# A three-block decoder layer on eight cores: the attention bias comes as one row, and the order of the first tile's work is changed

## The chip, the cores and the metric

The kernel runs on all 8 NeuronCores of one Trainium2 chip. Each core works on 8 of 64 sequences, shares nothing with the others and is not waited for by them, but all start together and read their inputs from the chip's memory at the same time. The metric is the device time of the slowest core in microseconds (us). TensorE's clock has two levels, 1.2 and 2.4 GHz; the profile gives what was granted as a share of the upper one (1.00 or 0.50; a value between is a mean over a stretch).

## The reference, cut to what matters

```python
# x: (64, 64, 256), c = ctx: (64, 64, 256)
# 1. "attention": with 64 tokens every position is global, so every score is masked
#    to -1e9, the softmax is uniform, and each token gets the mean of the values
v   = x @ Wv ;  out = mean(v over the 64 tokens, repeated per head) @ Wo + bo
x   = layernorm(x + out)
# 2. cross attention over channels: 8 heads of 8 channels, sequence axis is the 256
q, k, v = Wq@x + bq, Wk@c + bk, Wv@c + bv ;  q = rotary(q) ; k = rotary(k)
x   = layernorm(x + Wo @ (softmax(q k^T / sqrt(8)) v) + bo)
# 3. feed-forward with ternary weights and 8-bit activations
h   = layernorm(gelu(silu(bitlinear(x, w1, b1)))) ;  x = layernorm(x + bitlinear(h, w2, b2))
```

## The kernel before, in words

A core holds its 512 tokens as four tiles of 128 partitions by 256 (two sequences to a tile). Everything is written out by hand: each engine has its own list of instructions, run in the order of that list, and semaphores stand between the lists. There is no scheduler, so the order of the calls at the end of each engine's block is the order on the chip.

The program has three stages. In the **first** all inputs are loaded by one queue (SyncE's), in this order: tile 0 of x, the value half of the attention weights, tile 0 of ctx, the q/k weights, the output half of the attention weights, `bo_attn`, the rotary tables, the v/o weights, tiles 1 to 3 of ctx, tiles 1 to 3 of x, w1. TensorE makes the token means (`means`, L633; group 0 is tile 0, group 1 the other three), the mean values (`mean_values`, L646), their projection (`attend_mean`, L657), and the keys, values and queries (`project_k` L666, `project_v` L673, `project_q` L680). Between them stand `warm_up` matmuls (L624) whose result nobody reads. GpSimd adds the bias of the first block to x (`add_bo`, L330); VectorE adds the attention to that (`first_sum`, L1012), makes the layer norm (`first_statistics`, then the power -1/2 on GpSimd at L396, then `first_norm`, L1020, which writes `tokens`), rotates keys and queries (L1025, L1027), and keys and queries are split into two fp16 parts. SyncE's queue copies these parts into the stacks from which the scores are multiplied (`k_stack`, `q_stack`, L292). ScalarE moves what TensorE made out of PSUM (`keep_v` L478, `keep_k` L471, `keep_means` L483, `keep_mean_values` L491) and sums |w1| in two halves (`sum_abs`, L514).

The **second** stage is the cross attention: per tile 4 sets of score matmuls (L707), 8 exponentials on ScalarE (L498, 32 over all four tiles) and the weighted sums (L724). TensorE enters it when `keep_v(3)` is done, the stacks of tile 0 are there and two tiles of `x1` are made. Inside it TensorE also waits for numbers from VectorE (`sum_bounds` L687, and `wild`, a check of how large scores can be). Ahead of tile 3's stacks the same queue loads 9 rows of b1, then b2, ln_g and ln_b spread over 128 partitions (512 KB each of the last two). The **third** stage is the feed-forward part and the last layer norm, and stores.

In tile 0 the order on VectorE before is: `keep_means`, `keep_mean_values`, rotation of the keys, sum and split of the keys, `first_sum(0)`, statistics, largest key, norm, rotation of tile 1's keys, rotation of tile 0's queries. `bo_attn` is loaded by one DMA as 128 copies of the row.

## Time and profile before

| | before |
|---|---|
| device time, median of 2 runs | 120.42 us (119.55 to 121.3) |
| the profiled execution's own time | 119.55 us |
| its span on the slowest core (core 4) | 117.8 us |
| spans of the eight cores | 109.9 to 117.8 us |
| mean granted clock, core 4 | 0.809 (cores 0.809 to 0.904) |
| busy on core 4: TensorE, VectorE, ScalarE, GpSimd | 75%, 62%, 61%, 44% of the span |

The span runs from the first to the last instruction of a core; 1.75 us of the profiled execution lie outside it. The cores do the same work on other data, so the 7.9 us between their spans come from waits and from TensorE's clock. No engine is busy all the time: in the attention stage ScalarE is near its limit, ahead of it TensorE is.

### The profile page before, as it was taken

To read this page: it belongs to the slowest core of one execution; us is meant where nothing else is said; L and a number is where in the kernel's file an instruction comes from. 1 tells how busy PE (TensorE), PEld (TensorE's weight loads), DVE (VectorE), ACT (ScalarE), POOL (GpSimd) and SP (SyncE) were. 2 spreads that over 40 slices of the span, in tenths; PEclk is the share of its full clock that TensorE was granted. 3 is DMA by queue.
4 is the path that set the end of the run, shared out by engine and by line. 5 is a ranking of instruction groups with operands and counts; after the bars stand their busy time and mean duration, and the time that the engine had idled before them with its cause. 6 is when DMAs were issued, how large, how long until landed. Compare 5 with 4: busy or idle time off the path is not lost. (4 is left out here: it accounts for less than half of the span.)

```text
span 117.8 us, 2115 instructions; the slowest of 8 cores (109.9 to 117.8 us)
## 1 busy us (share of the span) xinstructions
PE 88.7 (75%) x704; PEld 55.7 (47%) x704; DVE 73.3 (62%) x218; ACT 72.1 (61%) x108; POOL 51.5 (44%) x107
## 2 busy tenths in 40 slices
PE   5986999987699788888269999987959620396900
PEld 5974788863244445354025343543822510285700
DVE  1016876467958722087605785287959576999881
ACT  0000812749698997979438299549980999949400
POOL 6009396016486368024500083027687128860150
PEclk9999955899959999999955579999655695558985
DMA  2899931365032211499900000000000000000024
GB/s 75 209 208 348 326 107 43 90 181 230 22 90 69 69 28 6 22 25 190 347 4 6 0 0 0 6 0 3 0 0 0 0 0 0 0 0 0 0 55 140
DMA packets 8797, 8.53 MB, mean 72 GB/s; under 512 B 2256, under 2 KB 7504, under 8 KB 8528
## 3 DMA queue, kind: packets, MB, share of 16 engines
q1 hardware_dynamic: 8784, 8.36, 27.9%
q8 instruction: 8, 0.13, 0.6%
q14 instruction: 5, 0.04, 0.2%
HBM read 5.72 MB, written 0.52 MB: 53 GB/s over the span
## 5 line engine op out<-in xcount | busy, mean ns | idle before, releaser
L498 ACT ACTIVATE probs<-score 128x1024 f32<-128x1024 f32 x32 | 31.3, 1038 | 8.2 <-PE score L707 8.1
L724 PE MATMUL pv<-probs,v_cols 128*32 128x256 f32 x256 | 20.2, 440 | 2.5 <-ACT probs L498 1.6
L624 PE MATMUL score<-ones_mean 128*128 128x128 f32 x56 | 12.7, 393 | 1.4 <-DVE mean_block L1259 1.4
L624 PEld LDWEIGHTS score<-ones_mean 128*128 128x128 f32 x56 | 11.6, 295 | 2.2 <-DVE mean_block L1259 1.4
L724 PEld LDWEIGHTS pv<-probs,v_cols 128*32 128x32 f32 x256 | 7.6, 121 | 10.5 <-issue 4.9
L707 PE MATMUL score<-q_stack,k_stack 32*128 32x256 f16 x128 | 7.5, 297 | 4.0 <-DMA q_stack<-q_parts 3.3
L396 POOL TENSOR_TENSOR rstd<-var,minus_half 128x1 f32<-128x1 f32 x8 | 4.6, 570 | 12.8 <-DVE var L1007 12.8
L478 ACT ACT_TABLE_LOAD x1 | 1.3, 1283 | 12.1 <-POOL v_cols L424 12.1
L356 POOL TENSOR_SCALAR u_parts<-u_col 128x3 bf16<-128x3 f32 x4 | 1.1, 285 | 16.3 <-DVE u_col L1171 16.3
L816 PE MATMUL misc<-ternary,shared 128*128 128x256 f16 x16 | 2.9, 345 | 5.4 <-ACT shared L548 5.4
L522 ACT ACTIVATE w_raw<-score,scale 128x1024 f32<-128x1024 f32 x4 | 4.5, 1116 | 3.5 <-PE score L789 3.4
L400 POOL TENSOR_TENSOR rstd<-var,minus_half 128x2 f32<-128x2 f32 x4 | 2.8, 704 | 8.4 <-DVE var L1148 8.4
L707 PEld LDWEIGHTS score<-q_stack,k_stack 32*128 32x128 f16 x128 | 2.2, 94 | 8.9 <-DMA k_stack<-k_parts 3.7
L330 POOL TENSOR_TENSOR x_s<-x_s,bo_attn_s 128x256 f32<-128x256 f32 x4 | 3.2, 809 | 6.9 <-DMA bo_attn_s<-bo_attn 6.4
L680 PE MATMUL misc<-tokens,qk_w_s 128*128 128x256 f32 x16 | 6.0, 514 | 0.1
L789 PE MATMUL score<-ternary,xq_t 128*128 128x512 f16 x16 | 5.9, 454 | 0.0
L737 PE MATMUL misc<-vo_w_s,o_raw 128*128 128x72 f32 x32 | 5.3, 317 | 0.5 <-DVE y L1140 0.3
L1197 DVE SCALAR_TENSOR_TENSOR w_raw<-hz,rstdh,ln_b_s 128x1024 f32<-128x1024 f32 x4 | 5.1, 1274 | 0.7 <-POOL rstdh L396 0.7
L737 PEld LDWEIGHTS misc<-vo_w_s,o_raw 128*128 128x128 f32 x32 | 4.7, 225 | 1.8 <-ACT o_raw L504 0.8
L1189 DVE SCALAR_TENSOR_TENSOR hz<-w_raw,mean_h,ln_g_s 128x1024 f32<-128x1024 f32 x4 | 5.0, 1282 | 0.6 <-POOL mean_h L378 0.6
L1140 DVE SCALAR_TENSOR_TENSOR y<-misc,bo_col,tokens 128x256 f32<-128x256 f32 x4 | 1.9, 482 | 5.0 <-PE misc L749 5.0
L413 POOL TENSOR_SCALAR w_raw<-w_raw,w_inv 128x1024 f32<-128x1024 f32 x4 | 4.4, 1118 | 1.4 <-DVE w_step L1115 1.4
(168 smaller groups left out, 211.4 us busy)
## 6 DMA issues: line engine op xcount, KB each, us to landing
w_raw<-w1t SPq DMA_DIRECT2D x1, 1024.0 KB, 10.7
k_stack<-k_parts SPq DMA_DIRECT2D x16, 64.0 KB, 2.7
q_stack<-q_parts SPq DMA_DIRECT2D x16, 64.0 KB, 2.0
w_raw<-w2t SPq DMA_DIRECT2D x1, 1024.0 KB, 5.1
attn_w_s<-attn_w SPq DMA_DIRECT2D x2, 256.0 KB, 4.7
ln_g_s<-ln_g SPq DMA_DIRECT2D x1, 512.0 KB, 9.3
ln_b_s<-ln_b SPq DMA_DIRECT2D x1, 512.0 KB, 9.9
out<-x SPq DMA_DIRECT2D x4, 128.0 KB, 1.9
```

Of the source, the lines that this page charges most:

```text
L396: nc.gpsimd.tensor_tensor(rstd[:, t:t + 1], var[:, t:t + 1], minus_half[:, :], ALU.pow).then_inc(done, 1)
L413: nc.gpsimd.tensor_scalar(raw, raw, w_inv[:, i:i + 1], ROUND32, ALU.mult, ALU.add).then_inc(w_round, 1)
L498: nc.scalar.activation(probs[n % RING][:, :, :], score[n % SCORE_PAIRS][:, :, :], ACT.Exp, scale=SCALE).then_inc(exped, 1)
L522: nc.scalar.activation(hidden[t], pair[:, :, :].rearrange("p a n -> p (a n)"), ACT.Silu, scale=scale1[:, t:t + 1]).then_inc(silu_made, 1)
L624: nc.tensor.matmul(bank[:, 0:P], ones_mean[:, :], ones_mean[:, :], start=True, stop=True)
L680: last = nc.tensor.matmul(misc[:, DIM * i:DIM * i + DIM], w, tokens[t][:, :], start=True, stop=True)
L707: last = nc.tensor.matmul(bank, k_stack[t][rows, j, keys], q_stack[t][rows, j, :], start=True, stop=True)
L724: last = nc.tensor.matmul(pv[ROWS * i:ROWS * i + ROWS, j // 2, :], v_cols[t][:, half, QUAD * j + i, :], weights, start=(half == 0 and j % ...
L737: last = nc.tensor.matmul(misc[:, at:at + PAIRS // 2 * V_COLS], o_raw[b][:, P * half:P * half + P], used_rows, start=True, stop=True)
L789: last = nc.tensor.matmul(pair[:, half, :], xq_t[t][:, m, :], w1q[:, m, columns], start=False, stop=(m == 1))
L1189: nc.vector.scalar_tensor_tensor(hz[t % 2][:, :], hidden[t], mean_h[:, t:t + 1], ln_g_s[:, :], ALU.subtract, ALU.mult).then_inc(hz_made, 1)
L1197: nc.vector.scalar_tensor_tensor(hy[t], hz[t % 2][:, :], rstdh[:, t:t + 1], ln_b_s[:, :], ALU.mult, ALU.add).then_inc(hy_made, 1)
```

## The change

- `bo_attn` is loaded as one row (1 KB) onto one partition, and a new matmul multiplies a row of ones with it, which puts it on all 128 partitions of a PSUM bank; ScalarE copies it to `bo_attn_s`, and `add_bo(0)` waits for that copy instead of the DMA.
- On TensorE that matmul, with its wait for the row, stands behind `mean_values(0)` in place of one of two warm-ups; `attend_mean(0)` is put ahead of `project_k(0)`, and `project_q(0)` ahead of `means(1)`.
- On VectorE `first_sum(0)` and its statistics stand ahead of the keys' rotation; the sum and split of tile 0's keys go to GpSimd (`split_k(0)`, three instructions); `largest_k(0)` and `rotate_k(1)` are moved behind the queries.
- On GpSimd all four `zero_v` and the ones of v stand ahead of `add_bo(0)`.
- On ScalarE a dummy Exp at the start loads the table; `sum_abs(0, 1)` is put ahead of `keep_k(3)` and `keep_v(3)`.
- One more constant is made (`ones_row`), so counts of `const_made` go up by one.

```diff
-            sp.dma_start(bo_attn_s[:, :], bo_attn.partition_broadcast(P)).then_inc(bo_attn_loaded, 16)
+            sp.dma_start(bo_row[:, :], bo_attn.partition_broadcast(1)).then_inc(bo_attn_loaded, 16)
...
-                    pool.wait_ge(bo_attn_loaded, 16)
+                    pool.wait_ge(bo_attn_kept, 1)
...
-            zero_v(0)
-            zero_v(1)
-            add_bo(0)
-            zero_v(2)
-            zero_v(3)
+            for t in range(TILES):
+                zero_v(t)
...
+            add_bo(0)
             pool.wait_ge(const_made, 1)
             power(0, var1_made, var1, rstd1, rstd1_made)
+            split_k(0)
...
+            act.wait_ge(const_made, 8)
+            nc.scalar.activation(table_dump[:, :], minus_half[:, :], ACT.Exp)
+            act.wait_ge(bo_spread, 1)
+            nc.scalar.copy(bo_attn_s[:, :], score[2][:, 1, 0:DIM]).then_inc(bo_attn_kept, 1)
             keep_v(0)
...
             keep_v(2)
+            sum_abs(0, 1)
             keep_k(3)
             keep_v(3)
-            sum_abs(0, 1)
...
             mean_values(0)
-            warm_up(2, score[2][:, 0, :])
+            pe.wait_ge(bo_attn_loaded, 16)
+            nc.tensor.matmul(score[2][:, 1, 0:DIM], ones_row[:, :], bo_row[:, :], start=True, stop=True).then_inc(bo_spread, 1)
+            warm_up(1, score[2][:, 0, :])
+            attend_mean(0)
             project_k(0)
-            attend_mean(0)
...
             project_k(1)
+            project_q(0)
             means(1)
-            project_q(0)
...
-            rotate_k(0)
-            dve.wait_ge(k_turned, 1)
-            nc.vector.tensor_tensor(k_full[0][:, :], k_rot[0][0][:, :], k_rot[1][0][:, :], ALU.add).then_inc(k_summed, 1)
-            split(0, k_full, k_summed, k_parts, k_high, k_low)
             first_sum(0)
             first_statistics(0)
-            largest_k(0)
+            rotate_k(0)
             first_norm(0)
-            rotate_k(1)
             rotate_q(0)
             split(0, q, q_ready, q_parts, q_high, q_low)
+            largest_k(0)
             bound_rows(0)
+            rotate_k(1)
```

TensorE in the first stage, before, from `mean_values(0)` to `project_v(1)` (L624 warm-up, L646 mean values, L666 keys, L657 attend, L673 values, L633 means, L680 queries):

```order
L646 MATMUL misc<-mean_t,attn_w_s 128x2 x3
L624 MATMUL score<-ones_mean 128x128 x2
L666 MATMUL score<-ctx_s,qk_w_s 128x256 [waits qk_w_loaded,ctx_loaded0]
L666 MATMUL score<-ctx_s,qk_w_s 128x256
L657 MATMUL misc<-attn_w_s,vmean 128x256 [waits vmean_kept,attn_w_loaded1]
L657 MATMUL misc<-attn_w_s,vmean 128x256
L624 MATMUL score<-ones_mean 128x128
L673 MATMUL score<-vo_w_s,ctx_s 128x128 [waits vo_w_loaded]
...
L666 MATMUL score<-ctx_s,qk_w_s 128x256 [waits ctx_loaded1]
...
L633 MATMUL pv<-mean_block,x_s 128x2 [waits x_loaded1]
...
L680 MATMUL misc<-tokens,qk_w_s 128x256 [waits xn1_made]
```

And now (the same operations are L630, L652, L672, L663, L679, L639, L686; the new matmul is L933):

```order
L652 MATMUL misc<-mean_t,attn_w_s 128x2 x3
L933 MATMUL score<-bo_row,ones_row 128x256 [waits bo_attn_loaded]
L630 MATMUL score<-ones_mean 128x128
L663 MATMUL misc<-attn_w_s,vmean 128x256 [waits vmean_kept,attn_w_loaded1]
L663 MATMUL misc<-attn_w_s,vmean 128x256
L672 MATMUL score<-ctx_s,qk_w_s 128x256 [waits qk_w_loaded,ctx_loaded0]
...
L679 MATMUL score<-vo_w_s,ctx_s 128x128 [waits vo_w_loaded]
...
L672 MATMUL score<-ctx_s,qk_w_s 128x256 [waits ctx_loaded1]
...
L686 MATMUL misc<-tokens,qk_w_s 128x256 [waits xn1_made]
...
L639 MATMUL pv<-mean_block,x_s 128x2 [waits x_loaded1]
```

TensorE now waits for the bias row right behind the mean values, with nothing but that wait ahead of the attend and key matmuls of tile 0; the queries have changed places with the means.

VectorE now, from `keep_mean_values` to the rotation of tile 1's keys (L1020 is `first_sum`, L1033 and L1035 the rotations, L1028 `first_norm`, L1050 and L1073 the largest key and query):

```order
L1003 COPY vmean<-misc 128x128
L1020 TENSOR_TENSOR x<-misc,x_s 128x256 [waits attn_made,x_biased]
L1009 BN_STATS stats<-x 128x6 [waits x1_made]
L1011 BN_AGGR mv<-stats 128x2 [waits stats1_made]
L1015 TENSOR_SCALAR var<-mv 128x1 [waits mv1_made]
L1033 SCALAR_TENSOR_TENSOR k_rot<-score,qk_w_s,rope_s 128x256 [waits k_made,rope_loaded]
L1035 SCALAR_TENSOR_TENSOR k_rot<-score,qk_w_s,rope_s 128x256
L1028 TENSOR_SCALAR tokens<-x,mv,rstd 128x256 [waits rstd1_made]
L1033 SCALAR_TENSOR_TENSOR q_rot<-misc,qk_w_s,rope_s 128x256 [waits q_made]
...
L1050 TENSOR_REDUCE top_k<-k_full 128x1 [waits k_summed]
```

Before, five instructions (two rotations, the sum, two parts of the split) stood between the first and the second of these rows.

## Rows read from the trace of the kernel before

**Rows 1.** Spans and granted clock of the cores: span, mean granted TensorE clock.

```profile
core 1: 116.1 us, clock 0.866
...
core 3: 115.1 us, clock 0.838
core 4: 117.8 us, clock 0.809
...
core 6: 109.9 us, clock 0.902
```

**Rows 2.** Timeline (start, us, engine, line), TensorE: core 3, 4, 6; last row each first scores.

```profile
12.15 0.71 PE L673 MATMUL score<-vo_w_s,ctx_s 128*128 128x128 f32 x4 [2.56 <-DMA vo_w_s<-vo_w]
...
31.07 0.41 PE L707 MATMUL score<-q_stack,k_stack 32*128 32x256 f16 x8 [0.57 <-issue]
...
26.38 0.41 PE L707 MATMUL score<-q_stack,k_stack 32*128 32x256 f16 x8 [0.57 <-issue]
...
24.65 0.41 PE L707 MATMUL score<-q_stack,k_stack 32*128 32x256 f16 x8 [0.57 <-issue]
```

**Rows 3.** Waits of core 4, 24 to 75 us: total us, times, longest.

```profile
PE score L707 <- DMA q_stack<-q_parts: 3.3, 1, 3.3
```

**Rows 4.** Timeline of core 4, all engines; in brackets the idle time before.

```profile
5.42 0.95 PE L646 MATMUL misc<-mean_t,attn_w_s 128*128 128x2 f32 x8
...
8.18 1.13 PE L657 MATMUL misc<-attn_w_s,vmean 128*128 128x256 f32 x4 [0.31 <-DMA attn_w_s<-attn_w]
...
8.96 0.72 POOL L330 TENSOR_TENSOR x_s<-x_s,bo_attn_s 128x256 f32<-128x256 f32 x1 [6.37 <-DMA bo_attn_s<-bo_attn]
...
11.61 1.13 PE L666 MATMUL score<-ctx_s,qk_w_s 128*128 128x256 f32 x4 [0.36 <-DMA ctx_s<-ctx_in]
...
11.98 0.42 DVE L1012 TENSOR_TENSOR x<-misc,x_s 128x256 f32<-128x256 f32 x1
12.05 1.28 ACT L478 ACT_TABLE_LOAD   x1 [12.05 <-POOL v_cols L424]
...
12.86 1.50 PE L633 MATMUL pv<-mean_block,x_s 128*128 128x2 f32 x12
...
14.01 0.41 DVE L1020 TENSOR_SCALAR tokens<-x,mv,rstd 128x256 f32<-128x256 f32 x1 [0.23 <-POOL rstd L396]
...
14.48 1.83 PE L680 MATMUL misc<-tokens,qk_w_s 128*128 128x256 f32 x4
...
16.10 1.06 PE L673 MATMUL score<-vo_w_s,ctx_s 128*128 128x128 f32 x4
```

**Rows 5.** Timeline of TensorE on core 6.

```profile
8.78 1.91 PE L666 MATMUL score<-ctx_s,qk_w_s 128*128 128x256 f32 x4
...
13.66 1.03 PE L666 MATMUL score<-ctx_s,qk_w_s 128*128 128x256 f32 x4
14.53 1.40 PE L633 MATMUL pv<-mean_block,x_s 128*128 128x2 f32 x12
15.78 1.11 PE L680 MATMUL misc<-tokens,qk_w_s 128*128 128x256 f32 x4
16.73 0.61 PE L673 MATMUL score<-vo_w_s,ctx_s 128*128 128x128 f32 x4
```

**Rows 6.** Windows of core 3, then 4: busy us of each engine, PEclk, DMA.

```profile
10.00:11.00 1.00, 0.00 (x0) 0.00 (x0) 0.00 (x0) 0.00 (x0) 1.00 (x2) 1.00 0.83 279
...
13.00:14.00 1.00, 0.16 (x1) 0.00 (x0) 0.96 (x3) 0.91 (x1) 0.01 (x1) 0.50 1.00 364
...
15.00:16.00 1.00, 1.00 (x4) 0.82 (x3) 0.68 (x1) 0.00 (x0) 1.00 (x2) 0.50 0.65 193
```

**Rows 7.** Timeline of ScalarE on core 4.

```profile
26.17 1.07 ACT L514 ACTIVATE abs_dump<-w_raw 128x1024 f32<-128x1024 f32 x1
...
31.87 1.94 ACT L498 ACTIVATE probs<-score 128x1024 f32<-128x1024 f32 x2 [0.90 <-PE score L707]
```

**Rows 8.** Groups of ScalarE on core 4: busy us, mean ns, idle before.

```profile
L504 ACT COPY o_raw<-pv 128x256 f32<-128x256 f32 x8 | 3.0, 378 | 2.5 <-PE pv L724 1.8 <-PE misc L737 0.7
```

More of the change, by code:

```diff
@@ L85, in build @@
         eye16 = sb("eye16", [P, P], F16)
+        bo_row = sb("bo_row", [1, DIM])
+        ones_row = sb("ones_row", [1, P])
         bo_attn_s = sb("bo_attn_s", [P, DIM])
@@ L184, in build @@
         b1_split, b1_spread, u_split, eye_b16_made = (sem(n) for n in ("b1_split", "b1_spread", "u_split", "eye_b16_made"))
-        bo_kept, x_biased = sem("bo_kept"), sem("x_biased")
+        bo_spread, bo_attn_kept, bo_kept, x_biased = (
+            sem(n) for n in ("bo_spread", "bo_attn_kept", "bo_kept", "x_biased"))
         means_made, means_kept, vmean_made, vmean_kept, attn_made = (
@@ L546, in keep_hidden @@
                 if t == half == 0:
-                    act.wait_ge(const_made, 7)
+                    act.wait_ge(const_made, 8)
                 nc.scalar.activation(gq_t[t][:, KCH // 2 * half:KCH // 2 * half + KCH // 2, :].rearrange("p a b -> p (a b)"),
@@ L553, in quantise_hidden @@
                 act.wait_ge(mulh_made, t + 1)
-                act.wait_ge(const_made, 7)
+                act.wait_ge(const_made, 8)
                 nc.scalar.activation(gq[t], hy[t], ACT.Identity, scale=mulh[:, t:t + 1],
@@ L560, in keep_both @@
                 keep_hidden(t, 1)
+            act.wait_ge(const_made, 8)
+            nc.scalar.activation(table_dump[:, :], minus_half[:, :], ACT.Exp)
+            act.wait_ge(bo_spread, 1)
+            nc.scalar.copy(bo_attn_s[:, :], score[2][:, 1, 0:DIM]).then_inc(bo_attn_kept, 1)
             keep_v(0)
@@ L919, in general_out_of_line @@
                 nc.switch_bb("pe_ended", parent=pe_body)
-            pe.wait_ge(const_made, 7)
+            pe.wait_ge(const_made, 8)
             warm_up(6, score[2][:, 0, :])
@@ L1256, in _ @@
             nc.vector.memset(ones_mean[:, :], 1.0 / (INNER * DIM)).then_inc(const_made, 1)
-            dve.wait_ge(const_made, 5)
+            nc.vector.memset(ones_row[:, :], 1.0).then_inc(const_made, 1)
+            dve.wait_ge(const_made, 6)
             nc.vector.memset(mean_block[0:SEQ, 0:1], 1.0 / SEQ).then_inc(const_made, 1)
```

## The prediction

> **What bounds the kernel now.** I read the spans of the cores first. The slowest is core 4, 7.9 us behind core 6 with the same work, and the slower cores have no other work but a lower clock or more waiting [rows 1]. The chain of waits reaches back only to the feed-forward stage, which the change doesn't touch, so the place to look is where the attention starts. The timelines put the first score matmul at 26.38 us on core 4, at 24.65 us on core 6 and at 31.07 us on core 3 [rows 2]. From there to the end core 4 takes 91.4 us, core 6 85.3 and core 3 84.0 (span minus start). So a core's time is made of its start, which the change can move, and of what follows, which it cannot move directly. What follows is longest on core 4, because TensorE waits 3.3 us there for tile 3's stacks, which stand in the queue behind ln_g and ln_b [rows 3].
>
> What sets the start? On core 4 TensorE waits little from 12.86 us on: the means of tiles 1 to 3, queries 0, values 1 and so on up to `project_v(3)` run end to end, and the score follows them [rows 4, 2]. So the start moves with the moment at which TensorE begins `project_v(1)` (16.10 us on core 4), if the clock behind it is the same. On core 4 it takes 10.28 us from there to the first score, on core 6 7.92 us [rows 4, 5, 2]: core 4 was granted 0.50 at 15 to 16 us [rows 6], core 6 was not slowed.
>
> **The change on TensorE, step by step, on core 4.** What the new order needs first is the bias row. It is issued behind the output half of the attention weights, whose landing releases `attend_mean(0)` at 8.18 us; the 128 copies landed at 8.96 us, when GpSimd started [rows 4]. The trace shows no transfer of one row, so the bounds are 5.4 us (it is there before `mean_values(0)` begins, no wait at all) and 8.96 us (as late as before). I take 8.2 us, since it stands in the same queue right behind those weights.
>
> From 8.2 us, start to start, with full-clock durations. The spreading matmul is half of a key pair: the pair takes 0.87 us (13.66 to 14.53), so 0.43 [rows 5]. A warm-up is about 0.2 (three stand in this stretch). Attend and keys 0 are like key pairs, 0.87 each. Values take about 0.5 (their row has 0.61 us, pipelined with the next). That is 0.43 + 0.6 + 1.74 + 0.5 = 3.3, so keys 1 could start at 11.5 us. They need ctx, which landed at 11.61 us [rows 4], perhaps 0.3 us earlier now as 127 KB less are ahead of it. They end at 12.5 us.
>
> Queries 0 need `tokens`. The row is on all partitions at 8.2 + 0.55 for the matmul, + 0.38 for ScalarE's copy [rows 8], + 0.72 for GpSimd's add [rows 4], + 0.15 of signals = 10.0 us; attend ends at 9.9 us, so `first_sum(0)` starts at 10.0 us instead of 11.98. From first sum to norm it took 2.03 us before (11.98 to 14.01); now the two rotations (0.48 each) stand inside GpSimd's power and end at 12.25, so `tokens` are made at 12.65 us, 1.77 us earlier than at 14.42.
>
> Then queries 0 take 0.95 us (15.78 to 16.73) and the means 1.25 us (14.53 to 15.78) [rows 5], and x for them landed by 12.86. `project_v(1)` starts at 12.7 + 0.95 + 1.25 = 14.9 us instead of 16.10: **1.2 us earlier**. About 0.7 of this is that queries 0 now run ahead of the fall of the clock (1.83 us in [rows 4] against 1.11 in [rows 5]); the rest is TensorE's waits in the stretch from 11 to 14.5 us, which go. With the low bound of the row (5.4) the attend matmuls wait for their weights as before (8.18), so only the 0.43 + 0.2 us of the matmul and the warm-up are saved, and it is 1.6 to 1.8 us; with the high bound (8.96) all shifts by 0.75 and it is 0.45 us.
>
> **What costs nothing, and what covers it.** GpSimd takes over the sum and split of keys 0 (some 2 us there): the stack is needed at 26 us and it is free from 12 us, as the means that its next `add_bo` needs are ready only at 15 us. If that cover went, `first_sum(1)` would be late. GpSimd's zeroing moved ahead of `add_bo(0)` runs in the time in which it waited for the bias, 6.37 us before [rows 4]. The table load of 1.28 us stood at 12.05 us ahead of `keep_v(0)` [rows 4]; at the start it is free, but before it also delayed nobody but ScalarE, which TensorE next needed for the means at 14.4 us. `sum_abs(0, 1)` ahead of `keep_k(3)` fits in the time in which ScalarE waits for TensorE's keys 3. It stood directly ahead of the first exponential (26.17 us, some 1.05 us [rows 7]), so exponentials 1 to 4 come about 0.5 us earlier; but ScalarE then waits 0.90 us ahead of the fifth at 31.87 us [rows 7], for a bound that VectorE makes from tile 1's queries, and that is tied to TensorE's chain and not to ScalarE. So this 0.5 us is given back. On VectorE `rotate_k(1)` comes later, and is done by about 20 us, just ahead of `first_sum(1)`.
>
> Sum: 119.55 - 1.2 = 118.35 us for an execution like the profiled one. That one is the faster of two runs, whose median is 120.42; 120.42 - 1.2 = 119.2. I take 118.7.
>
> **A rule against this change.** On core 3 TensorE stood idle for 2.56 us up to 12.15 us [rows 2], and the clock was 0.50 from 13 us [rows 6]; its start was the latest [rows 2]. The change makes a new idle stretch from 6.4 us (end of the mean values) to 8.2 us, on every core, with only two-column matmuls ahead of it. The Trainium skill says the same in general (TensorE: Matmul & The Clock Gate, HAM oscillation): a pause of TensorE for data brings its clock down, and the work behind the pause runs slow. The trace agrees on core 3. By it the sum would come out as in the second rival.
>
> **The rivals.**
> - *Nothing comes of it, 119.9 us.* The start comes earlier on all cores, and the gain is lost at tile 3's stacks, where cores that read ln_g and ln_b at the same time disturb each other. For it: core 4 waited 3.3 us there [rows 3]. Against: these DMAs are issued by the same chain of work, so they move with the start. Chance 0.20. That the row lands late is in here too.
> - *Slower, 122.5 us.* The new pause at 6.4 to 8.2 us leaves TensorE at 0.50 for the work behind it. Half clock makes 1.91 of 1.03 to 1.11 us for a key pair [rows 5], so the 6.4 us of work from the row to `project_v(1)` take up to 11.5 us and end at 19.7 instead of 14.9: 4.8 us later than forecast, 3.6 later than before. It decides for slower as soon as more than 1.2 us are lost, that is when over 1.6 us of this work run at a factor of 1.75; it gives 2.4 us back if no second slow stretch follows (10.28 against 7.92). I price it at 3 us over the profiled time. Against: core 6 ran its first key pair at half clock before, too, and started earliest of all [rows 5, 2]. Chance 0.13.
> - *Much faster, 116.3 us.* From the row on TensorE has no pause, where before it had three, and the slow stretch from 15 us on goes: core 4 then needs 7.92 us instead of 10.28 behind `project_v(1)`. Gain 1.2 + 2.4 = 3.6 from 119.55, less some 0.3 for another core taking over as the slowest (core 1 has 116.1 us [rows 1]). Chance 0.17.
>
> **How the numbers follow.** The forecast (start earlier by 0.5 to 2 us on the slowest core) has 0.50, with 117.6 to 119.8 us. The range for 8 in 10 takes in most of the faster rival and nothing-comes-of-it, and the lower part of the slower one: 116.4 to 121.5 us. A measurement of this kernel can tell about 2% from no change: below 118.0 or above 122.8 us. Below 118.0 lie the faster rival (0.17) and about a quarter of the forecast (0.13): 0.30. Above 122.8 lies most of a half of the slower rival and a little scatter: 0.09. The rest, 0.61, is within 2%.
>
> **What would show each step.** The wait of the new matmul for the row should end at about 8.2 us, and `first_sum(0)` start at 10 us. `tokens` of tile 0 should be written by 12.7 us, and `project_v(1)` start near 15 us; the first score 1 to 2 us earlier than 26.38, and the fifth exponential by as much, with ScalarE's wait ahead of it grown by 0.5 us. If the clock is 0.50 between 8 and 12 us on cores that were at full speed, the slower rival is at work. If starts are early and the wait for tile 3's stacks has grown by the same, the first rival. The prediction is wrong if `project_v(1)` isn't earlier on the slowest cores, or if what follows the first score changes by more than its start.

## The result, and the profile after

| | before | after |
|---|---|---|
| device time, median | 119.46 us (12 runs, 117.33 to 122.65) | 117.8 us (13 runs, 113.83 to 120.83) |
| the profiled execution, its own time | 119.55 us | 115.37 us |
| span of core 4, the slowest of both | 117.8 us | 113.6 us |
| spans of the eight cores | 109.9 to 117.8 us | 109.3 to 113.6 us |
| first score of the eight cores | 24.65 to 31.07 us, mean 26.75 | 24.01 to 27.22 us, mean 25.34 |
| from there to the end | 83.8 to 91.4 us, mean 87.3 | 83.8 to 87.9 us, mean 85.7 |

After is **faster**: the ratio of its time to before's is 0.968, with 0.9583 to 0.9776 as the 95% interval. The medians over all runs stand 1.66 us apart (1.4%). The ratio, here and below, is taken over the undisturbed runs, in which neither half of the chip runs slow and the time lies within 1.5% of the kernel's fastest (the profile after is of such a run, that before is not); where a kernel had too few of them, the median of all its runs and the spans of its cores over all runs stand instead. So a difference between these two profiles, core by core, can be scatter in part.

The spans of the cores in the profile after, to be set beside [rows 1]:

```profile
core 1: 111.9 us, clock 0.913
...
core 3: 111.0 us, clock 0.863
core 4: 113.6 us, clock 0.879
...
core 6: 109.6 us, clock 0.886
```

Core 6, the fastest before, gained 0.3 us, core 3 gained 4.1 and core 4 4.2. The fast cores stay as they were and the slow ones come nearer. On core 3 the gain lies in the start. On core 4, the slowest in both profiles, only 0.72 us does, and 3.5 us lie behind the first score (91.4 to 87.9 us), of which more below.

TensorE's timeline of core 4 after (start, us, engine, line, operation; in brackets the idle time before), to be read against [rows 4]:

```profile
6.35 1.71 PE L652 MATMUL misc<-mean_t,attn_w_s 128*128 128x2 f32 x8
7.98 1.21 PE L933 MATMUL score<-bo_row,ones_row 1*128 1x256 f32 x2
...
9.71 1.91 PE L663 MATMUL misc<-attn_w_s,vmean 128*128 128x256 f32 x4
11.42 1.91 PE L672 MATMUL score<-ctx_s,qk_w_s 128*128 128x256 f32 x4
...
13.55 1.05 PE L679 MATMUL score<-vo_w_s,ctx_s 128*128 128x128 f32 x4
...
14.66 1.03 PE L672 MATMUL score<-ctx_s,qk_w_s 128*128 128x256 f32 x4
15.53 1.03 PE L686 MATMUL misc<-tokens,qk_w_s 128*128 128x256 f32 x4
16.39 1.40 PE L639 MATMUL pv<-mean_block,x_s 128*128 128x2 f32 x12
17.65 0.69 PE L679 MATMUL score<-vo_w_s,ctx_s 128*128 128x128 f32 x4
```

Two things happened at once. The work on tile 0 ran slower: the mean values took 1.71 us (0.95 in [rows 4]), and attend and keys 0 took 1.91 us each, which is what half clock makes of them [rows 5]. The mean values stand *ahead* of the wait for the row, and core 4 did not wait for the row at all: this half clock is not the work of the new pause. The same holds for cores 0, 1, 2 and 7 (mean values 1.71 us, no wait for the row). Only cores 3 and 5 waited for it (3.1 and 0.8 us). In the profile before, cores 1, 6 and 7 began at half clock in the same way. So `project_v(1)` begins at 17.65 us, 1.55 us *later* than before. But nothing behind it is slow any more: the first score follows at 25.66 us, 8.01 us later, where before 10.28 us went by. That is the first row here; the second and third are the first scores of cores 3 and 6 [rows 2]:

```profile
25.66 0.41 PE L713 MATMUL score<-q_stack,k_stack 32*128 32x256 f16 x8 [0.58 <-issue]
...
27.22 0.41 PE L713 MATMUL score<-q_stack,k_stack 32*128 32x256 f16 x8 [0.57 <-issue]
...
24.01 0.41 PE L713 MATMUL score<-q_stack,k_stack 32*128 32x256 f16 x8 [0.57 <-issue]
```

All eight cores take 8.0 us from `project_v(1)` to the first score after. Before, cores 5 to 7 took 7.92 us, cores 0 and 1 8.6 to 8.8, and cores 2 to 4 10.3 to 10.5. The windows of core 3 after show what changed there (columns as in [rows 6], TensorE's busy us first, its granted clock third from the end):

```profile
8.00:10.00 2.00, 0.07 (x1) 0.07 (x1) 0.00 (x0) 0.00 (x0) 0.00 (x0) 0.70 1.00 295
10.00:12.00 2.00, 2.00 (x5) 1.35 (x6) 0.00 (x0) 0.37 (x1) 0.30 (x1) 0.50 1.08 384
12.00:15.00 3.00, 3.00 (x8) 2.36 (x8) 1.19 (x4) 0.00 (x0) 0.42 (x1) 0.50 0.77 305
15.00:24.00 9.00, 8.93 (x58) 7.89 (x57) 6.79 (x17) 4.79 (x14) 5.91 (x10) 0.97 0.22 63
```

This is the one core with a long wait for the row: its mean values took 0.95 us, and TensorE rests once, ahead of the row (3.1 us, up to 9.94 us). It is granted 0.50 for the work on tile 0, is busy all the time, and has 0.97 in the 9 us that come next. Before, the same core had 0.50 over the window from 15 to 24 us, and cores 2 and 4 had 0.62 and 0.63; after, no core has less than 0.97 there.

The stack wait of core 4 is hardly smaller than in [rows 3] (waits of core 4 after, 24 to 75 us: total us, times, longest):

```profile
PE score L713 <- DMA q_stack<-q_parts: 2.7, 1, 2.7
```

### The profile page after: what moved, and what is told of

Same layout as the page of the kernel before. It is cut to its first block and busy times, and to the rows that moved or that the text cites. A ratio compares the mean times of both kernels' runs of the same rounds, so it can differ in the third digit from the quotient of the medians.

```text
span 113.6 us, 2118 instructions; the slowest of 8 cores (109.3 to 113.6 us)
## 1 busy us (share of the span) xinstructions
PE 84.8 (75%) x704; PEld 55.1 (49%) x704; DVE 72.2 (64%) x216; ACT 72.7 (64%) x110; POOL 53.1 (47%) x110
## 5 line engine op out<-in xcount | busy, mean ns | idle before, releaser
L730 PE MATMUL pv<-probs,v_cols 128*32 128x256 f32 x256 | 18.3, 406 | 2.1 <-ACT probs L500 1.1
L630 PE MATMUL score<-ones_mean 128*128 128x128 f32 x54 | 13.0, 408 | 1.5 <-DVE mean_block L1268 1.5
L630 PEld LDWEIGHTS score<-ones_mean 128*128 128x128 f32 x54 | 12.0, 311 | 2.9 <-DVE mean_block L1268 1.5
L713 PE MATMUL score<-q_stack,k_stack 32*128 32x256 f16 x128 | 7.0, 289 | 3.2 <-DMA q_stack<-q_parts 2.7
L359 POOL TENSOR_SCALAR u_parts<-u_col 128x3 bf16<-128x3 f32 x4 | 1.1, 286 | 14.6 <-DVE u_col L1179 14.6
L480 ACT COPY v_cols<-score 128x128 f32<-128x128 f32 x8 | 1.8, 279 | 6.1 <-PE score L679 6.1
L795 PE MATMUL score<-ternary,xq_t 128*128 128x512 f16 x16 | 5.2, 407 | 0.0
L1208 DVE TENSOR_REDUCE toph<-w_raw 128x1 f32<-128x1024 f32 x4 | 4.9, 1220 | 0.1
```

What stands on the lines that cost most here:

```text
L630: nc.tensor.matmul(bank[:, 0:P], ones_mean[:, :], ones_mean[:, :], start=True, stop=True)
L713: last = nc.tensor.matmul(bank, k_stack[t][rows, j, keys], q_stack[t][rows, j, :], start=True, stop=True)
L730: last = nc.tensor.matmul(pv[ROWS * i:ROWS * i + ROWS, j // 2, :], v_cols[t][:, half, QUAD * j + i, :], weights, start=(half == 0 and j % ...
L795: last = nc.tensor.matmul(pair[:, half, :], xq_t[t][:, m, :], w1q[:, m, columns], start=False, stop=(m == 1))
L1208: nc.vector.tensor_reduce(toph[:, t:t + 1], hy[t], AX.X, ALU.max, apply_absolute_value=True).then_inc(toph_made, 1)
```

## The experiments

Two things seemed to make up a core's time: when its scores start, and whether it waits for tile 3's stacks. The first six experiments undo one part of the change each, or move three loads out of the way. Each diff is against the kernel named and is cut to the lines that matter. The kernel after itself was not run again in these sessions. "Before" beside a result is the median of the kernel before in the same session.

**The row.** After, with the bias loaded as 128 copies and without the matmul and ScalarE's copy:

```diff
-            sp.dma_start(bo_row[:, :], bo_attn.partition_broadcast(1)).then_inc(bo_attn_loaded, 16)
+            sp.dma_start(bo_attn_s[:, :], bo_attn.partition_broadcast(P)).then_inc(bo_attn_loaded, 16)
...
-            pe.wait_ge(bo_attn_loaded, 16)
-            nc.tensor.matmul(score[2][:, 1, 0:DIM], ones_row[:, :], bo_row[:, :], start=True, stop=True).then_inc(bo_spread, 1)
-            warm_up(1, score[2][:, 0, :])
+            warm_up(2, score[2][:, 0, :])
```

> The change with the bias loaded as before (128 copies, GpSimd waits for the DMA, no spreading matmul and no copy on ScalarE, two warm-ups in place of one). Theory of the clock: the new order of TensorE, not the row, is what keeps it from resting, and the pause ahead of the first projections goes, so the first score comes by 0.5 to 1 us earlier than with the change (24 to 25 us on most cores), time as with the change or up to 0.5% better: ratio to before 0.96 to 0.97. Theory of the shorter chain (the row makes tile 0's norm early): first_sum(0) is later by the 0.4 to 1 us that the copies take longer, and the ratio is 0.975 to 0.985. Theory of the tail (starts closer together shorten the wait for tile 3's stacks): ratio within 0.5% of the change's 0.968.

Measured: 119.18 us (6 runs; before 120.14). That is 0.96 us better than before, against 1.66 us for the whole change in another session; with a spread of 4 us between runs (116.63 to 120.63) this settles little. The scores began at 25.71 us in the mean over the cores, so one profile without the row can look as good as one with it (25.34 us).

**TensorE's order.** After, with keys 0 ahead of attend and the means ahead of queries 0:

```diff
-            attend_mean(0)
             project_k(0)
+            attend_mean(0)
...
-            project_q(0)
             means(1)
+            project_q(0)
```

> The change with TensorE's old order (keys 0 ahead of attend 0, means of tiles 1 to 3 ahead of queries 0). Theory of the clock: queries 0 and the means with their two-column matmuls come in the old order, TensorE rests again ahead of them or behind them, and some cores are granted 0.50 between 15 and 24 us; the ratio to before goes up to 0.98 to 1.0. Theory of the shorter chain: attend 0 is later by one key pair (0.9 to 1.9 us), so half of the gain goes, ratio about 0.985. Theory of the tail: ratio stays near 0.97 if the starts stay within 2 us of each other.

Measured: 118.4 us (before 120.14), ratio 0.9995 (0.9853 to 1.0138): open, too, at this spread. Its profile shows that the row alone does not keep the clock up: core 4 waited 0.2 us for the row, rested 1.3 us for x at 13 us, was granted 0.62 from 15 to 24 us and took 10.8 us from `project_v(1)` to the first score.

**VectorE's order.** After, with VectorE's old order, and the sum and split of keys 0 on VectorE again:

```diff
+            rotate_k(0)
+            dve.wait_ge(k_turned, 1)
+            nc.vector.tensor_tensor(k_full[0][:, :], k_rot[0][0][:, :], k_rot[1][0][:, :], ALU.add).then_inc(k_summed, 1)
+            split(0, k_full, k_summed, k_parts, k_high, k_low)
             first_sum(0)
...
-            split_k(0)
```

> The change with VectorE's old order (keys of tile 0 rotated, summed and split on VectorE ahead of the first sum; nothing of it on GpSimd). tokens of tile 0 come some 2 us later (about 14.5 to 15.5 us), and TensorE now has queries 0 ahead of the means, so it waits for them with nothing else to do. Theory of the clock: a rest of 1 to 2 us ahead of queries 0 and slow cores behind it, ratio 0.99 to 1.01. Theory of the shorter chain: 1 to 2 us lost, no more, ratio 0.98 to 0.985. Theory of the tail: 0.97 to 0.975.

Measured: 124.44 us (121.34 to 125.16; before 120.14), the worst of all. TensorE on core 4 shows the reason:

```profile
13.43 1.03 PE L671 MATMUL score<-ctx_s,qk_w_s 128*128 128x256 f32 x4
17.34 1.13 PE L685 MATMUL misc<-tokens,qk_w_s 128*128 128x256 f32 x4 [2.89 <-DVE tokens L1027]
18.31 1.70 PE L638 MATMUL pv<-mean_block,x_s 128*128 128x2 f32 x12
```

Queries 0 now stand ahead of the means, and their `tokens` come late: TensorE rests 2.89 us. The window from 15 to 24 us of the same core shows 0.74 as the granted clock:

```profile
15.00:24.00 9.00, 6.66 (x32) 6.28 (x33) 5.97 (x17) 1.54 (x6) 4.31 (x8) 0.74 0.20 58
```

The scores start at 30.85 us in the mean, 5.5 us later than after. So VectorE's order is what lets queries 0 stand where they are; whether it gains anything of its own is another question (below).

**ScalarE.** After, with `sum_abs(0, 1)` behind `keep_v(3)` and no early Exp:

```diff
-            sum_abs(0, 1)
             keep_k(3)
             keep_v(3)
+            sum_abs(0, 1)
...
-            nc.scalar.activation(table_dump[:, :], minus_half[:, :], ACT.Exp)
```

> The change with ScalarE's old order (second half of the sum of w1 behind the values of tile 3, no dummy Exp, so the table is loaded ahead of the first copy, which is now the bias). The first exponential comes 0.4 to 0.5 us later, and the wait ahead of the fifth shrinks by the same, so the time is that of the change within 0.3% if the 0.5 us is given back there as the prediction says (ratio 0.966 to 0.972); if it is not given back, 0.4% worse. The table load of 1.28 us ahead of the bias copy: it starts at once at the program's start if it has no wait ahead of it (nothing), or it stands ahead of the copy and delays x_biased by 1.3 us, which attend 0 hides in part.

Measured: 119.9 us (before 120.14), but its runs go from 113.2 to 120.58. It was tried again with less scatter (below).

**The three late loads.** After, with b2, ln_g and ln_b (1 MB and more) loaded behind tile 3's stacks and no longer ahead of them:

```diff
-                    sp.dma_start(b2_s[:, :], b2.partition_broadcast(P)).then_inc(b2_loaded, 16)
-                    sp.dma_start(ln_g_s[:, :], ln_g.partition_broadcast(P)).then_inc(ln_g_loaded, 16)
-                    sp.dma_start(ln_b_s[:, :], ln_b.partition_broadcast(P)).then_inc(ln_b_loaded, 16)
...
+            sp.dma_start(b2_s[:, :], b2.partition_broadcast(P)).then_inc(b2_loaded, 16)
+            sp.dma_start(ln_g_s[:, :], ln_g.partition_broadcast(P)).then_inc(ln_g_loaded, 16)
+            sp.dma_start(ln_b_s[:, :], ln_b.partition_broadcast(P)).then_inc(ln_b_loaded, 16)
             for t in range(TILES):
```

> The change with the loads of b2, ln_g and ln_b issued behind tile 3's stacks instead of ahead of them. Theory of the tail: the wait for tile 3's stacks goes on every core, and with it the low clock behind it; span minus start is 83.5 to 84.5 us on all eight cores (it was 83.8 to 87.9), and the time is start + 84 + 1.8 = 110.5 to 113 us, ratio to before 0.93 to 0.945. Theory that the stacks' wait is not what makes the slow tail (the clock falls there anyway): ratio 0.965 to 0.975.

The same edit in before:

> The kernel before with the same move of the three loads. Its distance to the run e5_ln_late is then the change's worth in the first stage alone. Theory of the start (the change's gain is the spread of the starts, whose slowest goes from 31.1 to 27.2 us): the two differ by 2 to 4 us. Theory of the tail (a good part of the gain is a shorter wait for tile 3's stacks): they differ by the 1.4 us of the mean start alone, and both have span minus start near 84.

Measured: 113.46 us for after with it (112.53 to 114.59; before 119.3), ratio 0.9616 (0.9517 to 0.9715), and 116.49 us (114.17 to 120.02) for before with it. The stack wait is gone in both. What TensorE waits for longest on core 4 between 24 and 75 us in after with the late loads:

```profile
PE pv L730 <- ACT probs L500: 1.9, 4, 0.7
PE misc L693 <- DVE bound L1080: 1.6, 1, 1.6
```

On core 4 the stack wait had also cost clock. The window from 60 to 70 us on core 4, first in after and then in after with the late loads:

```profile
60.00:70.00 10.00, 9.99 (x86) 4.63 (x89) 7.21 (x22) 7.66 (x10) 3.46 (x7) 0.72 0.01 2
```

```profile
60.00:70.00 10.00, 9.56 (x105) 4.30 (x105) 7.38 (x25) 8.52 (x12) 4.51 (x9) 1.00 0.14 54
```

In after with the late loads every core takes 83.8 to 85.3 us from its first score to its end. That made the start roughly readable in the span: a core with a span over 114 us is as a rule one whose scores began at some 29 us or later. Call it a **late core**. The line is not sharp, as what follows the first score takes 83.7 to 86.6 us over all profiles with late loads. After with late loads had none among its 48 core spans (6 runs of 8 cores; largest 112.7 us), before with late loads had 5 of 48 (largest 118.2). All later experiments but two use these loads.

**Filling the pause.** After, with three warm-ups ahead of the wait for the row:

```diff
             mean_values(0)
+            warm_up(3, score[2][:, 0, :])
             pe.wait_ge(bo_attn_loaded, 16)
```

> The change with three warm-ups more between the mean values and TensorE's wait for the bias row. Theory of the pause (the new wait holds or brings the clock at 0.50 for the projections of tile 0, which took 1.91 us each on all cores): on cores whose mean values ran at full clock the clock stays, keys 0 take 1.03 us and the first score comes 1.5 to 2 us earlier; ratio 0.955 to 0.965. Theory that the clock is low from the start there, pause or not: the warm-ups only cost 0.4 us each on those cores, first scores 0.5 to 1 us later, ratio 0.97 to 0.98.

And the same with the late loads:

> The run e5_ln_late with three warm-ups ahead of the wait for the row (as in e7_fill_pause, whose cores rose to full clock by 11 us in place of 13 to 14, with first scores of 23.6 to 26.4 against 24.0 to 27.2). Theory of the pause: the slowest core is 0.5 to 1 us faster than in e5_ln_late, time 112.5 to 113.5 us. Theory that the warm-ups only delay the row's matmul where the clock is low from the start: slowest core 0 to 0.8 us slower, time 114 to 115 us.

Measured: 117.38 us (before 119.3) and, with late loads, 114.32 us (114.25 to 114.77), ratio 0.979 (0.9683 to 0.9897). On cores that already run at half clock the warm-ups cost time themselves: on core 3 of the first of these kernels the matmul comes at 9.47 us with no wait, and attend still takes 1.91 us:

```profile
7.91 1.63 PE L630 MATMUL score<-ones_mean 128*128 128x128 f32 x6
9.47 1.22 PE L934 MATMUL score<-bo_row,ones_row 1*128 1x256 f32 x2
...
11.21 1.91 PE L663 MATMUL misc<-attn_w_s,vmean 128*128 128x256 f32 x4
```

On most of the other cores the clock stays up (in the profile with late loads four cores start their scores at 22.5 to 23.4 us), but the slowest core is not better: with late loads its span was 112.5 to 112.9 us in every run. The filling narrows the spread between runs and doesn't move the maximum.

**VectorE's part alone.** Before, with VectorE's new order and `split_k(0)` on GpSimd:

```diff
+            first_sum(0)
+            first_statistics(0)
             rotate_k(0)
-            dve.wait_ge(k_turned, 1)
-            nc.vector.tensor_tensor(k_full[0][:, :], k_rot[0][0][:, :], k_rot[1][0][:, :], ALU.add).then_inc(k_summed, 1)
-            split(0, k_full, k_summed, k_parts, k_high, k_low)
...
+            split_k(0)
             for t in range(1, TILES):
```

> The kernel before with only VectorE's new order and the split of keys 0 on GpSimd; bias load, TensorE and ScalarE as before. Tokens of tile 0 come 1.3 to 1.8 us earlier, but queries 0 stand behind the means on TensorE. Theory of the clock (TensorE must not rest): the waits for tokens on some cores go (1.4 us on core 0), the waits for DMAs stay, so a part of the slow cores is left: mean start 0.3 to 0.8 us earlier, ratio 0.985 to 0.995. Theory of the shorter chain: all of the gain is here, ratio 0.97.

Measured: 118.99 us (14 runs; before 119.3), ratio 1.0001 (0.9947 to 1.0056): nothing. In its profile the scores of cores 1, 5 and 6 start at 31.1 to 32.1 us, with spans of 115.0, 115.4 and 117.0 us, while the others have 107.4 to 113.0 us.

**Part by part with late loads.** Late loads and the old bias load (f1); late loads and TensorE's old order (f2); before with late loads, VectorE's new order and queries 0 ahead of the means (f3); after with late loads once more (f4); and later ScalarE's old order with late loads (f5). The first four ran in one session, f5 in another, with f6, g1 and g2 below.

> The run e5_ln_late with the bias loaded as before (128 copies, GpSimd waits for them, two warm-ups, no spreading matmul). With the three loads late, a core's span is its start plus 84 to 85.5 us, so spans show starts. e1_old_bias_load had a mean start of 25.7 us and a slowest of 27.3, the change 25.3 and 27.2. Theory of the row (the early bias keeps TensorE from waiting for tokens): starts and spans are later by 0.4 us in the median, and there are single late cores (spans over 114 us); median time 114 to 115 us. Theory that only the order counts: within 0.5 us of e5_ln_late's 113.46.

> The run e5_ln_late with TensorE's old order (keys 0 ahead of attend 0, means ahead of queries 0). Theory of the clock: queries 0 behind the means let TensorE rest or not by the loads' landing, single cores fall to 0.50 behind 15 us and their spans go over 114 us; median time 114.5 to 116 us (the kernel before with the same move had 116.49). Theory of the shorter chain: all spans 0.5 to 1 us longer, none over 114, time 114 to 114.5.

> The run e6_before_ln_late with two parts of the change alone: VectorE's new order (with the split of keys 0 on GpSimd) and queries 0 ahead of the means. No row, keys 0 ahead of attend 0, ScalarE as before. Theory that these two together are the change (each one alone is not: VectorE's order alone gave a ratio of 1.000, TensorE's order without it 1.03 by medians): median time 113.5 to 114.5 us. If the row or ScalarE's part is needed: 115 to 116.5 us.

> The kernel of e5_ln_late once more, beside the three others on the same chip, as their yardstick: all spans between 107 and 113 us, time 113 to 114 us. If the spans behind it scatter up to 116 us, the late starts are not gone with the change but rarer, and the gain is in how often they come.

> The run e5_ln_late with ScalarE's old order (second half of the sum of w1 behind the values of tile 3, no dummy Exp at the start). If the 0.5 us ahead of the first exponential is given back at the fifth, as the prediction has it: spans as in e5_ln_late and f4_late_again, median 109 to 110 us, time 113.4 to 114.6. If it is kept: median span 0.4 to 0.5 us longer.

| with late loads | median us (before) | ratio | late cores | largest span |
|---|---|---|---|---|
| f4: after | 114.55 (120.28) | 0.9547 (0.9367 to 0.9727) | 0 of 48 | 113.9 |
| f2: TensorE's old order | 114.61 (120.28) | 0.9535 (0.9373 to 0.9697) | 0 of 48 | 113.7 |
| f5: ScalarE's old order | 113.51 (119.51) | 0.9695 (0.9584 to 0.9806) | 0 of 48 | 113.1 |
| f1: no row | 117.16 (120.28) | 0.9594 (0.9451 to 0.9738) | 5 of 48 | 115.9 |
| f3: order of VectorE and queries, no row | 116.36 (120.28) | 0.9728 (0.9588 to 0.9869) | 10 of 48 | 116.6 |

The ratios overlap, and by them f1 stands with f4. The counts of late cores differ: with late loads, every kernel with the row has none, every one without the row and its wait has some. For the row alone this rests on few runs: f1's five late cores lie in four of its six runs (116.92 to 117.79 us), and its other two took 113.85 and 114.16 us, like those of f4. TensorE's order of attend and keys, of queries and means, is worth nothing that can be seen once the row is in, and ScalarE's part shows nothing either (f5 against 113.46 and 114.55 us in other sessions).

**Is it the row or its wait?** Two kernels remained. One is f1 (128 copies) in which TensorE waits for them behind the mean values, as it waits for the row; the other is before with late loads once more, in more runs.

```diff
+            pe.wait_ge(bo_attn_loaded, 16)
             warm_up(2, score[2][:, 0, :])
```

> The run f1_late_no_row (128 copies of the bias, no spreading matmul, no copy on ScalarE, late loads) with one wait more: TensorE waits behind the mean values for the bias DMA, which it does not need. Theory of the one wait (what keeps the clock up behind 15 us is that TensorE's rests for the loads are gathered into one, ahead of all projections): no waits of TensorE for vo_w, ctx or tokens are left, no core is granted under 0.9 behind 18 us, at most 1 span of 48 over 114 us (f1_late_no_row had 5), although each wait is longer by what the copies take. Theory of the row (the short transfer and the early norm do it): single slow cores as in f1_late_no_row, 4 or more spans over 114 us, median span above 111 us.

> The kernel before with the three loads late, once more (as e6_before_ln_late, 116.49 us, 5 of 48 spans over 114 us), as yardstick on this chip: single cores with spans over 114 us again, on which TensorE waited for vo_w, ctx or tokens and was granted 0.50 behind 15 us. Time 116 to 118 us. If no span is over 114 us and the time is within 0.5 us of the other three, the change's worth depends on the chip and not on its order.

Measured: the wait alone gave 115.28 us (114.13 to 116.0; before 119.51), ratio 0.9824 (0.9628 to 1.002); 2 of 48 spans are over 114 us, both 114.1 us. Before with late loads gave 118.56 us (12 runs; ratio 0.9935, 0.9708 to 1.0162), with 25 of 96 late and up to 118.7 us. TensorE's waits on core 4 with the wait alone, 6.5 to 24 us:

```profile
PE score L628 <- DMA bo_attn_s<-bo_attn: 3.5, 1, 3.5
```

It is one wait, as with the row. In its session the kernel stands between f5 (113.51 us, 0 of 48 late) and g2 (118.56 us, 25 of 96): the far end of the late cores is gone. Against f1 (5 of 48, another session) 2 of 48 prove nothing. The expectation of no core under 0.9 behind 18 us failed too: cores 3, 5 and 7 were granted 0.84, 0.83 and 0.81 from 15 to 24 us and took 9.4 us from `project_v(1)` to the first score. The wait costs more, since the 128 copies land later: 2.0 to 5.0 us over the cores, against 0 to 3.1 us for the row, and the scores begin at 27.32 us in the mean instead of 25.6 (f4).

What a late core looks like: TensorE on core 7 of before with late loads (g2), which spans 114.1 us.

```profile
11.62 0.71 PE L673 MATMUL score<-vo_w_s,ctx_s 128*128 128x128 f32 x4 [1.80 <-DMA vo_w_s<-vo_w]
...
13.36 1.13 PE L666 MATMUL score<-ctx_s,qk_w_s 128*128 128x256 f32 x4 [0.80 <-DMA ctx_s<-ctx_in]
14.92 1.97 PE L633 MATMUL pv<-mean_block,x_s 128*128 128x2 f32 x12 [0.42 <-DMA x_s<-x]
...
18.60 1.06 PE L673 MATMUL score<-vo_w_s,ctx_s 128*128 128x128 f32 x4
...
29.71 0.41 PE L707 MATMUL score<-q_stack,k_stack 32*128 32x256 f16 x8 [0.57 <-issue]
```

And its window from 15 to 24 us:

```profile
15.00:24.00 9.00, 9.00 (x35) 8.10 (x36) 4.87 (x11) 2.67 (x8) 4.51 (x9) 0.54 0.33 116
```

Three rests of 3.0 us together (for the v/o weights, ctx and x), and then 0.54 over 9 us in which TensorE is busy all the time. From `project_v(1)` to the first score it needs 11.1 us. Beside it the core with the longest wait of all in after with late loads (f4, core 7):

```profile
10.32 1.21 PE L933 MATMUL score<-bo_row,ones_row 1*128 1x256 f32 x2 [3.05 <-DMA bo_row<-bo_attn]
...
12.05 1.91 PE L663 MATMUL misc<-attn_w_s,vmean 128*128 128x256 f32 x4
13.76 1.91 PE L672 MATMUL score<-ctx_s,qk_w_s 128*128 128x256 f32 x4
...
27.87 0.41 PE L713 MATMUL score<-q_stack,k_stack 32*128 32x256 f16 x8 [0.57 <-issue]
```

```profile
12.00:15.00 3.00, 3.00 (x9) 2.41 (x8) 0.85 (x2) 0.00 (x0) 0.72 (x1) 0.50 1.00 396
15.00:24.00 9.00, 8.93 (x57) 7.89 (x55) 6.52 (x18) 4.15 (x12) 5.30 (x9) 0.91 0.21 66
```

The same 3 us of rest, in one piece and earlier. The slow stretch falls on the work of tile 0, and 0.91 is granted on the mean from 15 to 24 us. The scores start 1.84 us earlier than on the late core; the spans differ by 0.2 us only (113.9 against 114.1), as what follows took 86.0 us here and 84.4 there.

**What follows.** With the late loads the change pays in the first stage: 116.49 us and 5 of 48 late cores became 113.46 us and none in one session, and in another 25 of 96 stand against none of 48 (f5) and none of 64 (f6). Within the change the counts point to the row together with TensorE's wait for it (f1 against f4), and VectorE's order must go with it (the third experiment). With the loads where they were, no experiment shows which part makes the gain.

How it comes about is a reading of the traces. Before, TensorE ran up to each load as it landed, on some cores rested several times between 9 and 15.5 us, and was then granted 0.50 to 0.63 over the long run of work from 15 us on. The three cores with this stretch (2, 3 and 4) all began at full clock (mean values 0.95 us). After, keys 0 run at half clock in whole or in part on all cores (in the profile after and in f4), TensorE stays behind the landing of the loads by this, and no second rest comes. But on five cores of the profile after the half clock was there ahead of the row, so there it is a matter of how the execution began, and not of the change. Only where TensorE began at full clock can the wait have brought it, as on core 3.

That the wait is what matters and the row only makes it cheap is suggested by the kernel that waits for the copies, and not shown. Nor is it shown that the *lateness* of the rests decides. Core 5 of the profile before rested later and longer than core 3 did at first [rows 2]:

```profile
12.55 1.21 PE L673 MATMUL score<-vo_w_s,ctx_s 128*128 128x128 f32 x4 [2.77 <-DMA vo_w_s<-vo_w]
```

It rested no more, and took 7.92 us from `project_v(1)` to the first score. Core 3 rested again, for 1.26 us, and took 10.51 us. And with the row in, two cores that waited little for anything (after with late loads, core 0: 0.5 us for ctx; f5, core 1: no rest over 0.3 us) were granted 0.81 from 15 to 24 us and took 9.4 us. Which rests bring the slow stretch stays open.

## Why the prediction was wrong

I forecast 1.2 us (118.7 us, within 2% of before) and gave a gain over 2% a chance of 0.30. The median of 117.8 us lies inside the range, but the gain is 3.2% by the ratio, well clear of noise (1.4% by the medians of all runs). Point by point:

- **Where the time is made.** Right as a split: start of the scores plus the rest, with the stack wait in the rest. With late loads (f4) the rest is 84.3 to 86.0 us, and after still shows the stack wait at 2.7 us on core 4 [rows 3].
- **The row at 8.2 us.** Near on most cores: the matmul runs at 7.2 to 8.0 us, on core 3 at 9.94. On core 4 it did not even wait, as the mean values before it took until 7.98 us.
- **The 3.3 us of tile 0's work at full clock: this step failed.** From start to start the matmul took 1.15 us where I had 0.43, and attend and keys 0 took 1.71 each where I had 0.87. So keys 1 started at 14.66 us and not at 11.5. `first_sum(0)` started at 11.74 us instead of 10.0, `tokens` were made at 14.6 instead of 12.65, and `project_v(1)` began at 17.65 us instead of 14.9. The sum took core 4's full clock of one execution for granted, though core 6 had shown the other case [rows 5]. It is the half clock that my slower rival (0.13) feared, but not by its cause: that was the new pause, and core 4 had none. The rival's factor of 1.75 was low as well: start to start a pair took 1.71 us against 0.87.
- **"If the clock behind it is the same": this step failed as well.** I held the 10.28 us from `project_v(1)` to the first score fixed on core 4. It became 8.0 us on all eight cores. This was the mechanism of my much faster rival. It is 2.3 us on core 4 and 2.5 on core 3, two thirds of the 3.85 us that the latest start gained. The two came together, as the slower rival had half said (it "gives 2.4 us back"), though I priced that rival at 3 us longer: on core 4 `project_v(1)` was 1.55 us later and the score 0.72 us earlier. That half clock on tile 0 keeps TensorE behind the loads fits the traces (in the profile after, no core waits 0.3 us or more for a load behind its attend matmuls) and was not tried by itself.
- **One core instead of the slowest of eight.** I took the sum for core 4 and shifted the time by it. But the time is that of the slowest core, and which one that is changes from run to run. `project_v(1)` is later than before on core 4, and its score only 0.72 us earlier; the latest start, though, fell from 31.07 to 27.22 us. With the late loads, what goes is the late core, and there the sum should have been made on the latest core. With the loads where they were this is not enough: core 3, which started last, took 115.1 us, and the slowest was core 4, whose start was earlier than the mean (26.38 against 26.75 us) and whose rest was the longest (91.4 us). After it is core 4 again, by its rest of 87.9 us. The sum had no term for a shorter rest, and 3.5 of the 4.2 us that this core gained lie there.
- **The rule against this change.** Core 3 shows what I feared: 3.10 us of rest for the row and then half clock, 0.50 from 10 to 15 us. The Trainium skill (TensorE: Matmul & The Clock Gate, HAM oscillation) states that a pause for data brings the clock down for the work behind it. The trace agrees on core 3 after, and on core 3 before (2.56 us of rest, then 0.50 [rows 2, 6]). I weighed it for the new pause and not for the old ones. On core 3 the new pause is paid on the work on tile 0; the old ones were paid on the 8 us of work behind `project_v(1)`, which waits for nothing and which the scores wait for.
- **Costs at nothing.** Right for ScalarE as far as can be seen (113.51 us without its part, 113.46 and 114.55 with it in other sessions) and for the 0.5 us given back at the fifth exponential. The rows of ScalarE on core 4 show ScalarE's wait there grown to 1.50 us, from the 0.90 of [rows 7]; that exponential came 0.5 us earlier, where I had 1 to 2 us:

```profile
26.09 3.77 ACT L500 ACTIVATE probs<-score 128x1024 f32<-128x1024 f32 x4 [0.53 <-PE score L713]
31.36 1.94 ACT L500 ACTIVATE probs<-score 128x1024 f32<-128x1024 f32 x2 [1.50 <-PE score L713]
```

  GpSimd's split of keys 0 cost nothing, but the 1.77 us that VectorE's order was to bring for `tokens` brought nothing by itself either (ratio 1.0001). It is a condition for queries 0 to be ahead, and that order in turn gave nothing measurable.
- **Nothing comes of it, as the stacks eat it.** Not so in the profile after: the wait is 1.3 us in the mean over the cores, and 1.9 before. But it isn't ruled out that earlier and closer starts lengthen this wait. In four kernels of the experiments with the loads in their old place that start much like after (without the row, TensorE's old order, ScalarE's old order, the filled pause) it is 1.7 to 2.1 us. In VectorE's part alone, whose starts spread over 8 us, it is 0.4.

What stays open: the part behind the first score is 1.6 us shorter in the profile after (85.7 against 87.3 us in the mean), as much as the starts gained, and by the prediction's own test ("if what follows the first score changes by more than its start") it is wrong on core 4. The shorter wait for the stacks is part of it. Against an effect of the change speak three of the kernels that undo one part of after: their starts are like after's, and what follows takes 87.3 to 87.5 us in the mean, as before. With the filled pause it takes 88.2, in VectorE's part alone 84.8. I take most of it for scatter between executions, but no run settles it. The counts of late cores rest on 48 or more spans each, and on kernels without the stack wait; that the same thing makes the gain with the loads where they were is inferred. In favour: over all runs the slowest core has 115.4 us in the mean after, and 117.1 to 118.8 before. Against: without the row it has 117.2 us, and 116.5 and 116.6 in the two kernels that keep the row and undo TensorE's or ScalarE's order, so these runs single out no part.

## What to carry to other kernels

Where eight cores do the same work, ask of an edit what it does to the slowest core, and split each core's span at a common point before you sum: the core that starts last need not be the one that ends last, and a mean core hides both. Don't take the clock that one core had in one execution for fixed; look at the same instruction on all eight. Where TensorE must wait for loads anyway, one early wait ahead of a short piece of work may be cheaper than several ahead of the long one; the runs here fit this and don't prove it. And look in each queue for loads that stand ahead of something urgent and are needed by nobody yet: with three of them moved, after took 113.46 and 114.55 us in two sessions, 5.8 and 5.7 us under before. The ratios (0.9616 and 0.9547) overlap with that of the change alone. In before the same move gave 116.49 us (before 119.3) and 118.56 us (before 119.51).

## What the runs showed of the hardware

- The granted clock of the profile reads 1.00 ahead of its first change even where the matmuls ran slow. On core 4 after, the window from 9 to 15 us reads 1.00, and the attend and key matmuls in it take 1.91 us, as where 0.50 is recorded (core 3). Durations tell, not the column:

```profile
9.00:15.00 6.00, 6.00 (x21) 5.13 (x21) 2.38 (x7) 0.73 (x3) 1.88 (x3) 1.00 0.97 292
```

- One row of 1 KB behind 1.0 MB in the same queue was there at 7.96 and 9.94 us on the two cores that waited for it after, and by 8.0 us on the others. The 128 copies landed at 9.0 to 10.9 us in the profile before, and at 8.6 to 11.9 us in the kernel in which TensorE waits for them.
- The wait for the stacks (2.7 us on core 4) can cost twice: behind it 0.72 was granted over the window from 60 to 70 us, and 1.00 where the wait was gone. Not always: core 6 after waited 2.1 us there and kept 1.00.
